# Second pass of a graph layer: four row blocks per tile split into f16 halves and turned by DMA

## The chip, the cores and the metric

The kernel runs on one core of one Trainium2 chip. The metric is the device time of one execution in microseconds (us). Before the change the median of 3 runs is 3122.97 us (3122.68 to 3125.07).

## What is computed

10000 rows of 1024 f32 values go through a layer norm, a graph convolution over 2500 edges, a linear attention mix with 16 heads of 64, and a small gated feed-forward with 8 experts in 2 groups, top 2. Cut to what matters:

```
xn = layernorm(x)
x  = x + gnn(xn) + mix(xn)
x  = x + ffn(layernorm(x))
gnn: h = xn @ W.T + b; out[i] = sum over edges (i, j), self loop included, of norm * h[j]
mix: q, k, v = per-head products; phi = elu(.) + 1
     ctx = (phi_q @ (phi_k.T @ v)) / (phi_q . sum(phi_k) + eps); ctx @ Wo
ffn: shared = swiglu(f @ w_in.T) @ w_out.T; h = swiglu(f @ w1.T)
     softmax over 2 groups, softmax over the chosen group's 4 experts, top 2 weights w
     out = shared + sum over experts e of (h * w[e]) @ w2[e].T
```

## The kernel before

The rows are cut into 79 tiles of 128 rows (the last has 16). A first pass goes over all tiles for layer norm statistics, for phi_k.T @ v and the sum of phi_k over all rows, and for the edge sums, which are gathered and scattered into a table in memory, `agg_rows`. A middle part folds v's weights and Wo into one matrix M (`m_hi`, `m_lo` in `mreg`). The second pass, `walk2`, has all that the change touches. It loads a tile of x (`xin`) and of `agg_rows` (`gin`) and makes, in f32 rows: `xn`, the normalised tile; y, which is `xn` weighted and added to `gin`; phi, the ELU of q = xn @ Wq; a, which is phi times ksum, normalised per head; after `mix` the sum `xp`; and `xn2`, its layer norm.

TensorE wants the row blocks turned, with columns on partitions, and split into an f16 high and low half, so that three f16 products stand in for one f32 product. Before the change each of xn, y, a and xn2 is turned by TensorE (`turn2`, L892, eight 128x128 transposes into two PSUM banks); ScalarE copies the banks to the f16 high half (`high`, L671, two halves of 512 columns) and VectorE subtracts for the low half (`low`, L1265, two halves). `mix` (L903) is 96 products of 512 columns per tile in eight parts of twelve: for each half of the output columns y's two parts and then a's two. GpSimd computes the power -0.5 of the variance and the product of phi with the reciprocal z (L551). VectorE's `mixed` (L1272) takes a half of mix out of PSUM, adds x and the bias row times `rowsum` (L1282) and takes statistics. `gate_in` and `gate_out` (L1287, L1304) are a chain of 27 small VectorE operations, each waiting for the one before, with one ScalarE exponential between them.

The order on each engine is written out by hand: `walk2` runs `step(t)` on every engine, and a step works on several tiles at once: t in mix, n = t + 1 in x, q, y and a, p = t - 1 in xn2, the router and the gate, o = t - 2 in the feed-forward output. Engines wait for each other through counting semaphores. SP issues two loads and one store per step. The buffers xin, gin and xp have three slots.

## Time and profile before

| | us |
|---|---|
| median of 3 runs | 3122.97 |
| span of the profiled execution, first to last instruction | 3108.2 |
| TensorE busy | 2935.3 |
| VectorE busy | 2381.0 |
| ScalarE busy | 1211.9 |
| GpSimd busy | 367.1 |

The profiled execution's span is 14.8 us under the median; the rest lies before the first and behind the last instruction. Busy times are sums over the whole span and the passes differ, so a share is read within one stretch. TensorE's products are pipelined: one is listed with 0.38 us, and the next starts 0.22 us after it, so the distance of starts is what a product costs.

### The profile page before, as it was taken

The page shows a single profiled execution, that of the slowest core. Times are in us where ns is not written, and L with a number is a line of the kernel's source. Part 1 is how long each engine was busy: PE and PEld are TensorE (multiplying, and loading weights), DVE is VectorE, ACT ScalarE, POOL GpSimd, SP SyncE. Part 2 cuts the span into 40 slices and gives each one's busy share as a digit, 9 for nine tenths or more (in the row PEclk, how much of TensorE's full clock was granted, in tenths as well). Part 3 has the DMA queues.
Part 4 walks back from the last instruction along what each step waited for, and adds up shares of the span by engine and source line. Part 5 has one row for each costly group of instructions (what it writes and reads, how often), then busy time and mean ns, then how long its engine had stood idle before and what let it go on. Part 6 is the DMA issues. An engine that isn't in the chain of part 4 may idle for free.

```text
span 3108.2 us, 55762 instructions
## 1 busy us (share of the span) xinstructions
PE 2935.3 (94%) x18982; PEld 1927.2 (62%) x18982; DVE 2381.0 (77%) x5480; ACT 1211.9 (39%) x2058; POOL 367.1 (12%) x516
## 2 busy tenths in 40 slices
PE   5888888789999999999999999999999999999997
PEld 4877777646565656565666565656565656565664
DVE  6676677667878787878787878787878787878786
ACT  1777767543333333333333333333333333333331
POOL 2133333100000000000000000000000000000000
PEclk9899999899999999999999999999999999999999
DMA  9964444401111111111111111111111111111100
GB/s 313 351 211 131 131 127 134 150 14 62 41 61 41 61 41 61 41 61 41 61 41 61 41 61 41 61 41 61 44 58 46 56 42 60 53 49 54 48 30 22
DMA packets 79380, 241.28 MB, mean 78 GB/s; under 512 B 21422, under 2 KB 21422, under 8 KB 79096
## 3 DMA queue, kind: packets, MB, share of 16 engines
q1 hardware_dynamic: 62792, 176.87, 15.9%
q10 hardware_dynamic: 10672, 41.94, 3.4%
q0 software_dynamic: 5760, 20.97, 3.3%
q14 instruction: 131, 1.07, 0.1%
q8 instruction: 25, 0.41, 0.1%
HBM read 146.38 MB, written 93.39 MB: 77 GB/s over the span
## 4 chain that ended last, share of the span: by engine, by line
PE 65%; DVE 17%; DMA 7%; issue 6%; ACT 4%; POOL 1%; DVEq 0%; ACTq 0%; POOLq 0%; SPq 0%
PE ps L920 12%; PE ps L918 12%; PE ps L921 12%; PE ps L899 6%; PE ps L927 4%; PE ps L928 4%; PE ps L929 4%; DMA agg_rows<-xn,e_idx 4%; DMA xn<-in_x_dram,e_dst 3%; DVE zreg L1282 2%; PE ps L842 2%; DVE zreg L1270 2%; PE ps L958 1%; DVE zreg L1279 1%; ACT phi L698 1%
## 5 line engine op out<-in xcount | busy, mean ns | idle before, releaser
L918 PE MATMUL ps<-w_hi,zreg 128*128 128x512 f16 x1264 | 479.8, 380 | 0.0
L920 PE MATMUL ps<-w_lo,zreg 128*128 128x512 f16 x1264 | 479.8, 380 | 0.0
L921 PE MATMUL ps<-w_hi,zreg 128*128 128x512 f16 x1264 | 479.7, 380 | 0.0
L918 PE MATMUL ps<-mreg,zreg 128*128 128x512 f16 x1264 | 479.1, 379 | 0.0
L920 PE MATMUL ps<-mreg,zreg 128*128 128x512 f16 x1264 | 479.1, 379 | 0.0
L921 PE MATMUL ps<-mreg,zreg 128*128 128x512 f16 x1264 | 479.1, 379 | 0.0
L674 ACT ACTIVATE zreg<-ps,sc 128x512 f16<-128x512 f32 x316 | 200.1, 684 | 422.6 <-PE ps L899 422.6
L1373 DVE SCALAR_TENSOR_TENSOR phi<-ps,sc,phi 128x512 f32<-128x512 f32 x158 | 118.6, 751 | 256.8 <-ACT phi L702 256.8
L698 ACT ACTIVATE phi<-ps,sc 128x512 f32<-128x512 f32 x158 | 107.2, 678 | 471.0 <-PE ps L929 471.0
L551 POOL TENSOR_TENSOR phi<-phi,z 128x1024 f32<-128x1024 f32 x79 | 150.3, 1902 | 1142.3 <-DVE z L1390 1142.3
L1270 DVE SCALAR_TENSOR_TENSOR zreg<-ps,sc,zreg 128x512 f16<-128x512 f32 x316 | 221.4, 742 | 8.9 <-ACT zreg L674 6.0
L842 PE MATMUL ps<-wkb,phi 128*128 128x128 f32 x1264 | 159.5, 280 | 70.8 <-DVE mreg L1157 68.9
L921 PEld LDWEIGHTS ps<-w_hi,zreg 128*128 128x128 f16 x1264 | 123.9, 98 | 149.5 <-issue 0.8
L921 PEld LDWEIGHTS ps<-mreg,zreg 128*128 128x128 f16 x1264 | 123.7, 98 | 149.1
L1282 DVE SCALAR_TENSOR_TENSOR zreg<-wkb,rowsum,zreg 128x512 f32<-128x512 f32 x158 | 198.6, 1257 | 15.8
L920 PEld LDWEIGHTS ps<-w_lo,zreg 128*128 128x128 f16 x1264 | 123.9, 98 | 132.6 <-issue 0.7
L918 PEld LDWEIGHTS ps<-w_hi,zreg 128*128 128x128 f16 x1264 | 123.9, 98 | 130.8 <-issue 0.8
L920 PEld LDWEIGHTS ps<-mreg,zreg 128*128 128x128 f16 x1264 | 123.7, 98 | 123.2
L918 PEld LDWEIGHTS ps<-mreg,zreg 128*128 128x128 f16 x1264 | 123.7, 98 | 121.7 <-issue 0.3
L842 PEld LDWEIGHTS ps<-wkb,phi 128*128 128x128 f32 x1264 | 149.0, 194 | 78.0 <-issue 74.5
L713 ACT ACTIVATE exb<-exb 128x73 f32<-128x73 f32 x79 | 21.0, 265 | 434.8 <-DVE exb L1300 434.8
L546 POOL TENSOR_TENSOR mv<-mv,mhalf 128x1 f32<-128x1 f32 x79 | 42.7, 540 | 1164.8 <-DVE mv L1345 1164.8
(263 smaller groups left out, 6182.7 us busy)
## 6 DMA issues: line engine op xcount, KB each, us to landing
xreg<-in_x_dram SPq DMA_DIRECT2D x156, 512.0 KB, 3.3
greg<-agg_rows SPq DMA_DIRECT2D x78, 512.0 KB, 4.1
out_dram<-zreg SPq DMA_DIRECT2D x78, 512.0 KB, 2.6
agg_rows<-zreg ACTq DMA_DIRECT2D x10, 2048.0 KB, 15.0
agg_rows<-zreg ACTq DMA_DIRECT2D x16, 1024.0 KB, 5.5
zreg<-in_L_gnn_W_dram SPq DMA_DIRECT2D x1, 4096.0 KB, 14.3
agg_rows<-zreg ACTq DMA_DIRECT2D x1, 4096.0 KB, 13.4
zreg<-in_L_mix_Wo_dram SPq DMA_DIRECT2D x2, 1536.0 KB, 7.8
```

The lines of the kernel that those rows point to most:

```text
L551: pool.tensor_tensor(p3, p3, z16[:, :, None].to_broadcast([P, H, DH]), ALU.mult)\
L674: act.activation(dest[:, h * CH:(h + 1) * CH, :].rearrange("p c n -> p (c n)"), bank(h), ACT.Copy, scale=scale).then_inc(done, 1)
L698: act.activation(e, bank(2 + h), ACT.Relu, scale=q_ninv).then_inc(q_chain, 1)
L842: mm = pe.matmul(wide(2 + h, P, c), x1T[:, h * CH + c, :], wkbd[:, h * CH + c, :], start=True, stop=True)
L899: mm = pe.transpose(wide(h, P, c), what[:, (h * CH + c) * P:(h * CH + c + 1) * P], ident[:, :])
L918: pe.matmul(bank(4 + h), hi[:, c, :], u_hi[:, c, cols], start=(quarter == 0 and c == 0), stop=False)
L920: pe.matmul(bank(4 + h), hi[:, c, :], u_lo[:, c, cols], start=False, stop=False)
L921: mm = pe.matmul(bank(4 + h), lo[:, c, :], u_hi[:, c, cols], start=False, stop=(quarter == 3 and c == C - 1))
L927: pe.matmul(o, l_hi, r_hi, start=start, stop=False)
L928: pe.matmul(o, l_hi, r_lo, start=False, stop=False)
L1270: dve.scalar_tensor_tensor(o, bank(h), scale, g, ALU.mult, ALU.subtract).then_inc(done, 1)
L1282: dve.scalar_tensor_tensor(x_, bias_b[:, cols], rowsum[:, bass.ds(t.n, 1)], x_, ALU.mult, ALU.add)\
```

## The change

Within the second pass the turning leaves TensorE. Each of xn, y, a and xn2 is split while it still lies in rows: the f16 high half by ScalarE in one copy of 1024 columns, the low half by a subtraction of 1024 columns, on GpSimd for xn and a, on VectorE for y and xn2. The two halves stand side by side (`xs`, `ys`, `as_`, `ns`, each 128 x 2048 f16), and one DMA on SP's queue turns both (`dma_start_transpose` into `xT`, `yT`, `aT`, `nT`). There is one buffer of each, where y and a had three slots. `mix` takes all of y (parts 0 to 3) and then all of a (parts 4 to 7). The factor 1024 goes into the normalising scale of xn, and a's scale into z. The bias row times `rowsum` is made by ScalarE (`bias`) and added to x by GpSimd ahead of `mixed`, whose bias step goes. The steps' order is rearranged, and `walk2` starts one step earlier.

```diff
-        parts = zreg[:, 0:6 * D].bitcast(F16).rearrange("p (s k c n) -> p s k c n", s=RING, k=4, c=C)
-        yT_hi, yT_lo, aT_hi, aT_lo = [[parts[:, s, k] for s in range(RING)] for k in range(4)]
+        parts = zreg[:, 0:6 * D].bitcast(F16)
+        yT, aT = [parts[:, 2 * k * D:2 * (k + 1) * D].rearrange("p (k c n) -> p k c n", k=2, c=C) for k in range(2)]
+        xs, ys, as_, ns = [parts[:, 2 * k * D:2 * (k + 1) * D].rearrange("p (k n) -> p k n", k=2)
+                           for k in range(2, 6)]
...
+                p, o, n, m = t - 1, t - 2, t + 1, t + 2
+                if ahead:
+                    until(mix_read, count_of(p, 2, 2))
+                    until(y_lo, count_of(p, 1, 1))
                     if t.base == 0:
                         sp.wait_ge(mid_pe, 5)
-                    load2(t + 2)
-                if (t - 2).within(NT):
-                    sp.wait_ge(out_ready, count_of(t - 2, 2, 2))
-                    r, n = rows_of(t - 2)
-                    sp.dma_start(out[r, :], xp[(t - 2).slot][0:n, :]).then_inc(stored[(t - 2).slot], 16)
+                    load2(m)
+                if post:
+                    until(n_hi, count_of(p, 1, 1))
+                    until(n_lo, count_of(p, 1, 1))
+                    until(fin_done, count_of(o, 1, 1))
+                    sp.dma_start_transpose(nT[:, :, :, :].rearrange("p k c n -> p (k c) n"),
+                                           ns.rearrange("p k n -> p (k n)")).then_inc(n_turned, 16)
+                if prep:
+                    until(y_hi, count_of(n, 1, 1))
+                    until(y_lo, count_of(n, 1, 1))
+                    until(y_mixed, count_of(t, 1, 1))
+                    sp.dma_start_transpose(yT.rearrange("p k c n -> p (k c) n"),
+                                           ys.rearrange("p k n -> p (k n)")).then_inc(y_turned, 16)
+                if ahead:
+                    until(x_hi, count_of(m, 1, 1))
+                    until(x_lo, count_of(m, 1, 1))
+                    until(q_done, count_of(n, 2, 2))
+                    sp.dma_start_transpose(xT[:, :, :, :].rearrange("p k c n -> p (k c) n"),
+                                           xs.rearrange("p k n -> p (k n)")).then_inc(x_turned, 16)
+                if last:
+                    until(out_ready, count_of(o, 2, 2))
+                    r, rows = rows_of(o)
+                    sp.dma_start(out[r, :], xp[o.slot][0:rows, :]).then_inc(stored[o.slot], 16)
+                if prep:
+                    until(a_hi, count_of(n, 1, 1))
+                    until(a_lo, count_of(n, 1, 1))
+                    until(mix_done, count_of(t, 2, 2))
+                    sp.dma_start_transpose(aT.rearrange("p k c n -> p (k c) n"),
+                                           as_.rearrange("p k n -> p (k n)")).then_inc(a_turned, 16)
...
+                if p.within(NT):
+                    pool.wait_ge(ln2_chain, count_of(p, 3, 3))
                     pool.tensor_tensor(mv2[:, 1:2], mv2[:, 1:2], mhalf[:, 0:1], ALU.pow).then_inc(rstd2_ready, 1)
-                if (t + 1).within(NT):
-                    n = t + 1
+                if m.within(NT):
+
+                    pool.wait_ge(x_hi, count_of(m, 1, 1))
+                    pool.tensor_tensor(xs[:, 1, :], xn[:, :], xs[:, 0, :], ALU.subtract).then_inc(x_lo, 1)
+                if n.within(NT):
                     pool.wait_ge(z_chain, count_of(n, 4, 4))
                     p3 = phi[:, :].rearrange("p (h d) -> p h d", d=DH)
                     pool.tensor_tensor(p3, p3, z16[:, :, None].to_broadcast([P, H, DH]), ALU.mult)\
                         .then_inc(a_ready, 1)
+                if m.within(NT):
+
+                    pool.wait_ge(bias_ready, count_of(m, 1, 1))
+                    pool.tensor_tensor(xin[m.slot], xin[m.slot], biased, ALU.add).then_inc(xb_ready, 1)
+                if n.within(NT):
+                    pool.wait_ge(a_hi, count_of(n, 1, 1))
+                    pool.wait_ge(a_ready, count_of(n, 1, 1))
+                    pool.tensor_tensor(as_[:, 1, :], phi[:, :], as_[:, 0, :], ALU.subtract).then_inc(a_lo, 1)
...
+                act.wait_ge(xn_ready, count_of(t, 1, 1))
+                wait(act, x_turned, count_of(t - 1, 16, 16))
+                act.activation(xs[:, 0, :], xn[:, :], ACT.Copy).then_inc(x_hi, 1)
+
+            def bias(t):
+
+                wait(act, xb_ready, count_of(t - 1, 1, 1))
+                act.activation(biased, bias_b[:, :], ACT.Copy, scale=rowsum[:, bass.ds(t.n, 1)])\
+                   .then_inc(bias_ready, 1)
...
+                if post:
+                    act.wait_ge(xn2_ready, count_of(p, 1, 1))
+                    wait(act, n_turned, count_of(o, 16, 16))
+                    act.activation(ns[:, 0, :], xn2[:, :], ACT.Copy, scale=LN_SCALE).then_inc(n_hi, 1)
+                if prep:
+                    elu(n, 0)
+                    act.wait_ge(y_ready, count_of(n, 1, 1))
+                    wait(act, y_turned, count_of(t, 16, 16))
+                    act.activation(ys[:, 0, :], gin[n.slot], ACT.Copy, scale=s_y).then_inc(y_hi, 1)
+                    elu(n, 1)
+                if last:
+                    act.wait_ge(h_turned, count_of(o, 1, 1))
                     wait(act, ffn_done, count_of(t - 3, 2, 2))
+                    act.activation(hwT_hi[:, :, :].rearrange("p c n -> p (c n)"), ps[:, 1, 0:2 * P], ACT.Copy)\
                        .then_inc(h_hi, 1)
+                    act.activation(sh3T[:, :], ps[0:3 * HID, 1, 2 * P:3 * P], ACT.Copy).then_inc(h_hi, 1)
+                if ahead:
+                    normalise(m)
+                    bias(m)
+                if prep:
+                    act.wait_ge(a_ready, count_of(n, 1, 1))
+                    wait(act, a_turned, count_of(t, 16, 16))
+                    act.activation(as_[:, 0, :], phi[:, :], ACT.Copy).then_inc(a_hi, 1)
+                if post:
                     act.wait_ge(gate_chain, count_of(p, GATE_N, GATE_EXP))
                     act.activation(exb[:, :], exb[:, :], ACT.Exp).then_inc(gate_exp, 1)
...
+                side, h, first = part // 4, part // 2 % 2, part % 2 == 0
+                if part == 0:
+                    pe.wait_ge(y_turned, count_of(t, 16, 16))
+                    if t.base == 0:
+                        pe.wait_ge(m_lo_done, 2 * C)
+                if side == 0 and first:
                     wait(pe, mix_read, count_of(t - 1, 2, h + 1))
+                if part == 4:
+                    pe.wait_ge(a_turned, count_of(t, 16, 16))
+                l, u_hi, u_lo = (yT, w_hi, w_lo) if side == 0 else (aT, m_hi, m_lo)
                 cols = slice(h * HALF, (h + 1) * HALF)
+                for c in range(0 if first else CH, CH if first else C):
+                    pe.matmul(bank(4 + h), l[:, 0, c, :], u_hi[:, c, cols], start=(side == 0 and c == 0),
                               stop=False)
+                    pe.matmul(bank(4 + h), l[:, 0, c, :], u_lo[:, c, cols], start=False, stop=False)
+                    mm = pe.matmul(bank(4 + h), l[:, 1, c, :], u_hi[:, c, cols], start=False,
+                                   stop=(side == 1 and c == C - 1))
+                if part == 3:
+                    mm.then_inc(y_mixed, 1)
+                if side == 1 and not first:
                     mm.then_inc(mix_done, 1)
...
+            do(dve.reciprocal(a_inv, s_a))
+            dve.wait_ge(mv_kept, NT)
+            do(dve.tensor_scalar(mvt[:, :, :], mvt[:, :, :], LN_SCALE, None, ALU.mult))
+            do(dve.tensor_scalar(dis2[:, :], dis2[:, :], 1.0 / LN_SCALE, None, ALU.mult))
...
             def mixed(t, h):
 
                 cols = slice(h * HALF, (h + 1) * HALF)
                 x_ = xp[t.slot][:, cols]
                 dve.wait_ge(mix_done, count_of(t, 2, h + 1))
-                if t.i is not None or t.turn >= 1:
-                    dve.wait_ge(stored[t.slot], t.turn * 16)
+                if h == 0:
+                    dve.wait_ge(xb_ready, count_of(t, 1, 1))
+                    if t.i is not None or t.turn >= 1:
+                        dve.wait_ge(stored[t.slot], t.turn * 16)
                 dve.scalar_tensor_tensor(x_, bank(4 + h), t_inv, xin[t.slot][:, cols], ALU.mult, ALU.add)\
                    .then_inc(mix_read, 1)
                 dve.wait_ge(mix_read, count_of(t, 2, h + 1))
-                dve.scalar_tensor_tensor(x_, bias_b[:, cols], rowsum[:, bass.ds(t.n, 1)], x_, ALU.mult, ALU.add)\
-                   .then_inc(xp_ready, 1)
-                dve.wait_ge(xp_ready, count_of(t, 2, h + 1))
                 return dve.bn_stats(stats2[:, h, :], x_)
...
+                    dve.wait_ge(xn_ready, count_of(n, 1, 1))
                     dve.wait_ge(g_loaded[n.slot], n.turn * 16 + 16)
                     dve.scalar_tensor_tensor(gin[n.slot], xn[:, :], dis2[:, bass.ds(n.n, 1)], gin[n.slot],
                                              ALU.mult, ALU.add).then_inc(y_ready, 1)
+                if post:
+                    dve.wait_ge(rstd2_ready, count_of(p, 1, 1))
+                    wait(dve, n_lo, count_of(o, 1, 1))
+                    dve.tensor_scalar(xn2[:, :], xp[p.slot][:, :], mv2[:, 0:1], mv2[:, 1:2], ALU.subtract,
+                                      ALU.mult).then_inc(xn2_ready, 1)
+                    dve.wait_ge(n_hi, count_of(p, 1, 1))
+                    dve.scalar_tensor_tensor(ns[:, 1, :], xn2[:, :], LN_SCALE, ns[:, 0, :], ALU.mult,
+                                             ALU.subtract).then_inc(n_lo, 1)
+
+                def phi_q(h):
+
+                    cols = slice(h * HALF, (h + 1) * HALF)
+                    dve.wait_ge(qexp_done, count_of(n, 2, h + 1))
+                    dve.scalar_tensor_tensor(phi[:, cols], bank(2 + h), q_inv, phi[:, cols], ALU.mult, ALU.max)\
+                        .then_inc(elu_ready, 1)
+
+                if prep:
+                    phi_q(0)
+                    dve.wait_ge(y_hi, count_of(n, 1, 1))
+                    dve.scalar_tensor_tensor(ys[:, 1, :], gin[n.slot], s_y, ys[:, 0, :], ALU.mult,
+                                             ALU.subtract).then_inc(y_lo, 1)
+                    phi_q(1)
...
-                    dve.tensor_scalar(z16[:, :], z16[:, :], Z_EPS, None, ALU.add).then_inc(z_chain, 1)
+                    dve.tensor_scalar(z16[:, :], z16[:, :], Z_EPS, a_inv, ALU.add, ALU.mult).then_inc(z_chain, 1)
                     dve.wait_ge(z_chain, count_of(n, 4, 3))
                     dve.reciprocal(z16[:, :], z16[:, :]).then_inc(z_chain, 1)
-                if now:
-                    mixed(t, 0)
-                if prep:
-                    low(n, y_hi, y_lo, yT_hi[n.slot], yT_lo[n.slot], s_y)
+                if last:
+                    for h in range(2):
+                        x_ = xp[o.slot][:, h * HALF:(h + 1) * HALF]
+                        dve.wait_ge(ffn_done, count_of(o, 2, h + 1))
+                        dve.tensor_tensor(x_, bank(6 + h), x_, ALU.add).then_inc(out_ready, 1)
                 if post:
                     gate_in(p)
                     gate_out(p)
-                if prep:
-                    low(n, a_hi, a_lo, aT_hi[n.slot], aT_lo[n.slot], s_a)
+                if now:
+                    mixed(t, 0)
```

On GpSimd, one turn of the second pass, before (`phi`, `z` as above; `mv` holds the variance; ISA rows are register work):

```order
L546 TENSOR_TENSOR mv<-mv,mhalf 128x1
L549 ISA
L551 TENSOR_TENSOR phi<-phi,z 128x1024
L545 ISA
L546 TENSOR_TENSOR mv<-mv,mhalf 128x1
```

and after (`zreg` holds the f16 halves, `xreg` the x tiles, `wvbd` the bias rows):

```order
L581 TENSOR_TENSOR mv<-mv,mhalf 128x1
L584 REGISTER_ALU
L585 TENSOR_TENSOR zreg<-xn,zreg 128x1024
L587 ISA
L589 TENSOR_TENSOR phi<-phi,z 128x1024
L594 TENSOR_TENSOR xreg<-xreg,wvbd 128x1024
L596 REGISTER_ALU
L598 TENSOR_TENSOR zreg<-phi,zreg 128x1024
L580 ISA
```

One operation over whole rows has become four: x's low half, a, x plus bias, a's low half.

On VectorE, from z to the first operations of the gate, before:

```order
L1390 RECIPROCAL z<-z 128x16
L1279 SCALAR_TENSOR_TENSOR zreg<-ps,sc,xreg 128x512
L1282 SCALAR_TENSOR_TENSOR zreg<-wkb,rowsum,zreg 128x512
L1285 BN_STATS stats<-zreg 128x6
L1270 SCALAR_TENSOR_TENSOR zreg<-ps,sc,zreg 128x512 x2
L1292 SCALAR_TENSOR_TENSOR lg<-ps,sc,gbias 128x10
L1293 TENSOR_SCALAR gs<-lg 128x1
L1294 TENSOR_SCALAR gs<-gs 128x1
L1295 SCALAR_TENSOR_TENSOR exb<-gs 128x1
L1296 SCALAR_TENSOR_TENSOR v<-pen_a,gs,pen_b 128x8
L1297 TENSOR_TENSOR v<-v,lg 128x8
```

and after:

```order
L1406 TENSOR_REDUCE z<-phi 128x16
L1409 TENSOR_SCALAR z<-z,sc 128x16
L1411 RECIPROCAL z<-z 128x16
L1416 TENSOR_TENSOR zreg<-ps,zreg 128x512 x2
L1311 SCALAR_TENSOR_TENSOR lg<-ps,sc,gbias 128x10
L1312 TENSOR_SCALAR gs<-lg 128x1
L1313 TENSOR_SCALAR gs<-gs 128x1
L1314 SCALAR_TENSOR_TENSOR exb<-gs 128x1
L1315 SCALAR_TENSOR_TENSOR v<-pen_a,gs,pen_b 128x8
L1316 TENSOR_TENSOR v<-v,lg 128x8
```

`mixed(t,0)`, with L1279 to L1285, has moved behind the gate, y's low half (L1270) has gone from here, and the two additions of the feed-forward output (L1416) stand ahead of the gate.

## Rows read from the trace of the kernel before

**Rows 1.** Stretch 1500 to 2000 us: busy us of each engine, granted clock
```profile
core 0: us, PE busy (x) PEld busy (x) DVE busy (x) ACT busy (x) POOL busy (x), PEclk, DMA share, GB/s
1500.00:2000.00 500.00, 497.44 (x3132) 302.52 (x3131) 398.52 (x897) 166.45 (x292) 39.07 (x32) 1.00 0.13 51
```
**Rows 2.** Line L551, whole span: duration ns min/median/max, first and last start us
```profile
L551 POOL TENSOR_TENSOR phi<-phi,z x79: 1892/1902/1905, 642.7 to 3040.6; 128x1024 f32<-128x1024 f32 x79
```
**Rows 3.** TensorE in order of time: start us, us, engine, line, operation
```profile
1501.28 1.04 PE L899 MATMUL ps<-ident,phi 128*128 128x128 f32 x8
1502.15 0.38 PE L918 MATMUL ps<-mreg,zreg 128*128 128x512 f16 x1
...
1504.74 0.38 PE L918 MATMUL ps<-w_hi,zreg 128*128 128x512 f16 x1
```
**Rows 4.** GpSimd's row operation and VectorE's bias step beside it, in order of time
```profile
1524.29 1.90 POOL L551 TENSOR_TENSOR phi<-phi,z 128x1024 f32<-128x1024 f32 x1 [14.19 <-DVE z L1390]
1524.94 1.80 DVE L1282 SCALAR_TENSOR_TENSOR zreg<-wkb,rowsum,zreg 128x512 f32<-128x512 f32 x1
```
**Rows 5.** First pass: one line's durations on GpSimd, and a stretched one beside VectorE
```profile
L495 POOL TENSOR_TENSOR mv_slot<-mv_slot,mhalf x79: 537/567/991, 104.5 to 578.8; 128x1 f32<-128x1 f32 x79
174.81 0.87 POOL L495 TENSOR_TENSOR mv_slot<-mv_slot,mhalf 128x1 f32<-128x1 f32 x1 [2.53 <-DVE mv_slot L1105]
174.83 0.81 DVE L1205 TENSOR_SCALAR xn<-xn,e_mv,e_sc 128x1024 f32<-128x1024 f32 x1
```
**Rows 6.** VectorE in order of time, one tile of the second pass
```profile
1506.73 0.74 DVE L1279 SCALAR_TENSOR_TENSOR zreg<-ps,sc,xreg 128x512 f32<-128x512 f32 x1
1507.51 0.75 DVE L1282 SCALAR_TENSOR_TENSOR zreg<-wkb,rowsum,zreg 128x512 f32<-128x512 f32 x1
1508.30 0.69 DVE L1285 BATCH_NORM_STATS2 stats<-zreg 128x6 f32<-128x512 f32 x1
...
1509.33 0.15 DVE L1345 TENSOR_SCALAR mv<-mv 128x1 f32<-128x1 f32 x1
...
1510.92 0.81 DVE L1356 TENSOR_SCALAR xn<-zreg,mv 128x1024 f32<-128x1024 f32 x1
1511.64 1.28 DVE L1361 SCALAR_TENSOR_TENSOR greg<-xn,dis,greg 128x1024 f32<-128x1024 f32 x1
...
1521.25 1.21 DVE L1382 SCALAR_TENSOR_TENSOR phi<-phi,ksb 128x1024 f32<-128x1024 f32 x1
...
1523.75 0.17 DVE L1388 TENSOR_SCALAR z<-z 128x16 f32<-128x16 f32 x1
...
1529.84 0.17 DVE L1297 TENSOR_TENSOR v<-v,lg 128x8 f32<-128x8 f32 x1
...
1536.14 1.41 DVE L1270 SCALAR_TENSOR_TENSOR zreg<-ps,sc,zreg 128x512 f16<-128x512 f32 x2
```
**Rows 7.** ScalarE in order of time, one tile of the second pass
```profile
1503.07 1.24 ACT L667 ACTIVATE xn<-xreg,mvt 128x1024 f32<-128x1024 f32 x1
1507.97 0.38 ACT L686 ACTIVATE hwT_hi<-ps 128x256 fp32r<-128x256 f32 x1 [3.66 <-PE ps L942]
...
1508.47 1.08 ACT L674 ACTIVATE xT_hi<-ps 128x512 f16<-128x512 f32 x2
1515.44 0.69 ACT L698 ACTIVATE phi<-ps,sc 128x512 f32<-128x512 f32 x1 [5.89 <-PE ps L929]
...
1517.36 0.67 ACT L698 ACTIVATE phi<-ps,sc 128x512 f32<-128x512 f32 x1
```
**Rows 8.** GpSimd by line: filling a row block; busy us, mean ns, idle before
```profile
L470 POOL MEMSET ksb<- 128x1024 f32 x1 | 1.0, 960 | 0.0
```
**Rows 9.** DMA issues: count, size of each, median us from issue to landing
```profile
out_dram<-zreg SPq DMA_DIRECT2D x78, 512.0 KB, 2.6
...
mreg<-in_L_ffn_w_dram SPq DMA_DIRECT2D x8, 128.0 KB, 4.3
```
**Rows 10.** The last tile: VectorE's xn2 and TensorE's first router product
```profile
3082.22 0.81 DVE L1356 TENSOR_SCALAR xn<-zreg,mv 128x1024 f32<-128x1024 f32 x1 [0.33 <-POOL mv L546]
3088.04 0.23 PE L927 MATMUL ps<-fin_hi,nT_hi 128*128 128x138 f16 x1 [1.63 <-DVE nT_lo L1270]
```

More of the change, by code:

```diff
@@ L355, in walk2 @@
         def walk2(eng, step):
-            for t in range(-1, P2_FIRST):
+            for t in range(-2, P2_FIRST):
                 step(Tile(t))
@@ L677, in _ @@
             act.wait_ge(mid_pe, 3)
             act.wait_ge(mid_dve, MID_ALL)
-            act.wait_ge(mv_kept, NT)
-            normalise(Tile(0))
+            act.wait_ge(bias_loaded, 16)
             def step(t):
-                if (t - 2).within(NT):
-                    act.wait_ge(h_turned, count_of(t - 2, 1, 1))
+                post, last, prep, ahead = [(t + d).within(NT) for d in (-1, -2, 1, 2)]
+                p, o, n, m = t - 1, t - 2, t + 1, t + 2
+                if post:
[10 more added lines that the diff above has]
+                    act.wait_ge(h_turned, count_of(o, 1, 1))
@@ L716, in step @@
-                if (t + 2).within(NT):
-                    normalise(t + 2)
             walk2(act, step)
@@ L889, in _ @@
                           start=True, stop=True).then_inc(m_done, 1)
-            def turn2(t, ready, what, turned, free, free_at):
-                pe.wait_ge(ready, count_of(t, 1, 1))
-                for h in range(2):
-                    if free is not None:
-                        wait(pe, free, free_at(h))
-                    for c in range(CH):
-                        mm = pe.transpose(wide(h, P, c), what[:, (h * CH + c) * P:(h * CH + c + 1) * P],
-                                          ident[:, :])
-                    mm.then_inc(turned, 1)
@@ L935, in step @@
                     mix(t, 0)
-                if last:
-                    pe.wait_ge(gate_chain, count_of(o, GATE_N, GATE_N))
-                    wait(pe, out_ready, count_of(t - 3, 2, 2))
-                    for g in range(NGRP):
-                        pe.transpose(ps[:, 7, g * P:(g + 1) * P],
-                                     hw[:, g * EPG:(g + 1) * EPG, :].rearrange("p e h -> p (e h)"), ident[:, :])
-                    pe.matmul(ps[0:3 * HID, 7, 2 * P:3 * P], sh3[:, :].bitcast(F32), ident[:, :],
-                              start=True, stop=True).then_inc(h_turned, 1)
                 if prep:
```

190 lines of the change are left out of this document (59 added, 131 removed).

## Prediction

> **What bounds the kernel now.** I read the share by stretches first, then the row that repeats once per tile, then the lists of single instructions of one tile. In the steady part of the second pass TensorE is busy 497.44 of 500 us at a granted clock of 1.00, VectorE 398.52, ScalarE 166.45, GpSimd 39.07 [rows 1]. The GpSimd product of phi and z runs once per tile, 79 times, first at 642.7 and last at 3040.6 us: (3040.6 - 642.7) / 78 = 30.74 us per tile [rows 2]. So TensorE sets the pace before, VectorE has some 6 us per tile to spare, and everything that happens to the pace is multiplied by 78.
>
> **What TensorE is relieved of.** One group of eight transposes holds up the next product from 1501.28 to 1502.15, 0.87 us [rows 3]; x, y, a and xn2 have one group each, so 4 x 0.87 = 3.48 us per tile go. If TensorE stayed the bound a tile would take 30.74 - 3.48 = 27.26 us. The 96 products of mix, twelve to a part at 1504.74 - 1502.15 = 2.59 us [rows 3], only change order: y's four parts first, a's four last.
>
> **What the others take on.** Splitting in row layout changes the other engines' work. ScalarE does four whole-row copies to f16 (and one for the bias rows) in place of eight half-row ones out of PSUM. VectorE loses four of its eight low halves outright, does the other four as two whole rows, and loses both bias steps. GpSimd, which had 1.90 us of row work per tile, gets three more whole-row operations: x's low half, x plus bias, a's low half. The work that VectorE loses is not on the path of today; what counts is how the new steps hang together, because they form one ring through the engines:
>
> VectorE mixed(p,1), statistics, y, xn2; ScalarE high half of xn2, the ELU halves with y's high half between them, h, normalise, x's high half; GpSimd x's low half, a, x plus bias, a's low half; VectorE gate, mixed(t,0); and again mixed.
>
> The last link, from GpSimd to VectorE, is no semaphore. It is a lock that the trace shows from both sides. When the GpSimd product ran from 1524.29 to 1526.19, a VectorE operation with two SBUF inputs, begun at 1524.94, took 1.80 us instead of 0.75 and ended 0.55 us after it [rows 4, 6]. And when VectorE ran a 0.81 us row operation from 174.83, a one-column GpSimd operation that else takes 0.54 took 0.87 and ended 0.04 us after it [rows 5]. So one waits for the whole instruction of the other, even where its own is tiny. The gate has three tiny VectorE operations with two SBUF inputs one after another (from L1295 to L1297 before); while GpSimd has work queued, each gets in only between two GpSimd operations.
>
> The Trainium skill, "SBUF — State Buffer", SBUF: two separate sides, says of the port pair that VectorE and GpSimd share that it is held for the full instruction; by that rule the tiny ones are held too, which no run here shows yet, and the ring below stands.
>
> **The ring in numbers**, 0 being the start of mixed(p,1):
> - VectorE: mixed and statistics end at (1509.33 + 0.15 - 1506.73) less the bias step that goes, 1508.30 - 1507.51 = 0.79: 1.96 us [rows 6]. y (1.28) takes its place at once and ends near 3.2; the small GpSimd power for the variance starts beside it and is held up, ending at about 3.5. xn2 0.81: to 4.3.
> - ScalarE, from 4.35: five row operations would be 1.24 each [rows 7]; on the ring are four of them (xn2's, y's, xn's, x's), 4.96, two ELU halves at 1517.36 - 1515.44 = 1.92, 3.84, and h at 1508.47 - 1507.97 = 0.50: 9.30, to 13.65.
> - GpSimd, from 13.70: x's low half p; then a. VectorE comes to z's small scaling at about 14.2 (2.50 us after phi times ksum, 1523.75 - 1521.25), finds x's low half running, and a starts 0.54 us after that ends (1524.29 - 1523.75) [rows 4, 6]; a itself 1.90; then p, p, with the tiny VectorE operations of 0.2 and 0.25 between: 3p + 2.89.
> - VectorE: from L1297 to the end of the gate 1536.14 - 1529.84 = 6.30, mixed(t,0) 0.78 and its statistics 0.69 [rows 6]: 7.77.
>
> Sum: 13.70 + 3p + 2.89 + 7.77 = 24.36 + 3p.
>
> p, a GpSimd operation with two whole rows as inputs, is not in the trace. The nearest row, 1.90, reads one whole row and 16 values spread out [rows 2]; filling a row without reading takes 0.96 [rows 8]. If spread values cost as much as a row, p = 1.90; if they cost nothing, the second row adds 1.90 - 0.96, p = 2.84. I take 2.2, nearer to the row with the same operation and output: 24.36 + 6.6 = 30.96 us. The ends give 30.06 and 32.88; if z's scaling isn't held, 0.5 less.
>
> The Trainium skill, "GPSIMD Engine Reference", Elementwise — side-by-side cycle accounting, gives 4497 ns for two f32 inputs of 2048 columns; half of that is an estimate of 2.25 us, and the sum would be 31.1 us per tile. No run here has that operation.
>
> **The transposes and their queue.** Each moves 512 KB in 2048 pieces of 256 bytes. Bounds: a plain store of 512 KB lands in 2.6 us; the expert weights, 128 KB in 1024 short pieces, in 4.3, so 8.6 for 2048 if the pieces count [rows 9]. I take 4.5, since the size, layout and partitions are the plain store's. That is hidden: x, y and a have over 10 us each, because TensorE does y first and a last. xn2's is the tight one: its low half ends at about 4.3 + 1.24 + 1.28 = 6.9, and TensorE is 27.26 - 10.36 - 1.4 = 15.5 us into its step when it wants it. All four stand on SP's queue with the loads and the store. Queued ahead of the next loads is a's transpose, which waits for the end of mix; the loads are wanted only at 11 us, so 4.5 us there cost nothing. Without that cover each microsecond is paid 78 times.
>
> **Ends of the pass.** In the last tile xn2 starts at 3082.22 and the router's products at 3088.04 [rows 10]: 5.8 us, against 0.81 + 1.24 + 1.28 + 4.5 = 7.8. With as much for the first tile and the extra step I add 5 us.
>
> **The forecast.** 78 x (30.96 - 30.74) = 17, plus 5: the span goes from 3108.2 to 3130. The profiled span is 14.8 us under the median of 3122.97, so 3145 us, 0.7% slower: the removed 3.48 us come back as waiting for the ring. Its own range is 24.36 + 3p at p = 1.90 with z not held, 29.56: 3123 - 92 + 5 = 3036; and at p = 2.84, 32.88: 3123 + 167 + 5 = 3295.
>
> **Rivals.**
> - Faster, TensorE stays the bound. If VectorE's tiny operations slip in beside GpSimd, the gate needs no wait, the ring shrinks by over 4 us and a tile takes 27.26: 3123 - 271 + 5 = 2857. For it: both held rows have a long operation on one side at least, and the tiny VectorE case isn't in them. Against: the one-column operation was held too.
> - Faster, same ring, cheap GpSimd. f16 operands, or spread values that are dear, bring p under 2.1, and the ring is shorter than 30.7. At p = 1.90, 30.06: 3123 - 53 + 5 = 3075.
> - Slower, the queue becomes the bound. Four transposes and three plain issues (some 1.1 us) must fit in a tile. From (30.96 - 1.1) / 4 = 7.5 us each they set the pace. At the upper bound of 8.6: 35.5 us, 3123 + 371 + 5 = 3499. Against: 16 engines take 512 KB in 2.6 us otherwise.
>
> The Trainium skill, "VectorE: DVE Perf Modes", The three transpose paths, gives 1309 ns for one 128x128 block by DMA; sixteen in a row would be 20.9 us, and then this rival would end far beyond 3499. "DMA: Bandwidth & Descriptors", Latency and other measured facts, gives 261 GB/s, 2.0 us for 512 KB, and the queue would be no bound. Nothing in the trace decides between them.
>
> **How the numbers follow.** Ring through GpSimd 0.60: slower 0.34, within 0.2% 0.06, faster 0.20 (the second rival), since 2.1 us for p is near the break-even. TensorE the bound 0.16. Queue the bound 0.19. Other 0.05, of which 0.04 faster. Faster 0.40, same 0.06, slower 0.54; 0.2% is about what a measurement of this kernel tells from no change. The range reaches down to the TensorE-bound case and up to p = 2.84, 2845 to 3300; most of the queue's case is left out.
>
> **What the profile after would show.** Right: TensorE idle some 3 to 4 us per tile before its first y part, waiting for VectorE's mixed(t,0); GpSimd's four row operations back to back; L1314 to L1316 of the new kernel (the three tiny ones) stretched to 1 or 2 us. Wrong: TensorE busy throughout and 27.3 us per tile (no lock); waits on DMA at the router's products or ELU (queue). A granted clock that falls in TensorE's new gaps would make it slower still; nothing of before has such gaps inside the pass.

## The result, and the profile after

| | before | after |
|---|---|---|
| median of 4 runs, us | 3124.02 | 3016.19 |
| span of the profiled execution, us | 3108.2 | 3013.1 |
| mean distance of two tiles (GpSimd's phi times z, 78 distances), us | 30.74 | 29.23 |

The ratio is 0.9655, 95% interval 0.9641 to 0.9668: the changed kernel is 3.5% faster, where the forecast was 0.7% slower. The time lies inside the range, on the other side of no change.

The stretch from 1500 to 2000 us of the changed kernel with its columns (busy time of the engines, granted clock, DMA share, GB/s), as [rows 1] had them of before:

```profile
core 0: us, PE busy (x) PEld busy (x) DVE busy (x) ACT busy (x) POOL busy (x), PEclk, DMA share, GB/s
1500.00:2000.00 500.00, 472.24 (x2749) 258.65 (x2748) 414.23 (x799) 181.94 (x255) 151.67 (x86) 0.98 0.52 124
```

TensorE now idles 27.8 us in these 500, some 1.6 us per tile. The groups of TensorE and VectorE in the same stretch show where: its only wait is for VectorE's `mixed` (L1301), and the small operations of the gate (L1314 to L1316) and z's scaling (L1409) have grown.

```profile
L959 PE MATMUL ps<-w_hi,zreg 128*128 128x512 f16 x272 | 106.3, 391 | 27.8 <-DVE zreg L1301 27.8
```

```profile
L1315 DVE SCALAR_TENSOR_TENSOR v<-pen_a,gs,pen_b 128x8 f32<-128x8 f32 x17 | 37.0, 2177 | 0.6
...
L1409 DVE TENSOR_SCALAR z<-z,sc 128x16 f32<-128x16 f32 x17 | 24.7, 1452 | 0.6
...
L1316 DVE TENSOR_TENSOR v<-v,lg 128x8 f32<-128x8 f32 x17 | 21.7, 1274 | 0.6
...
L1314 DVE SCALAR_TENSOR_TENSOR exb<-gs 128x1 f32<-128x1 f32 x17 | 13.0, 762 | 0.6
```

Before, L1295 to L1297 were these three, with means of 0.16, 0.23 and 0.17 us (L1297 in [rows 6]):

```profile
L1296 DVE SCALAR_TENSOR_TENSOR v<-pen_a,gs,pen_b 128x8 f32<-128x8 f32 x16 | 3.6, 227 | 0.6
...
L1295 DVE SCALAR_TENSOR_TENSOR exb<-gs 128x1 f32<-128x1 f32 x16 | 2.5, 159 | 0.6
```

One tile in order of time (start, length), first GpSimd, then VectorE. GpSimd's L585 makes x's low half, L589 a, L594 x plus bias and L598 a's low half. L1314 ends at 1530.29, where L594 does (1530.27), and L1315 at 1532.37, where L598 does (1532.35); each tiny operation gets through where a GpSimd operation ends. So it is in 35 of the 79 tiles; in 41 the same happens one GpSimd operation earlier, L1314 ends with L589, L1315 with L594, and L1316 is the one that ends with L598, which is why its mean is 1.27 us although it takes 0.17 here.

```profile
1523.51 2.14 POOL L585 TENSOR_TENSOR zreg<-xn,zreg 128x1024 f16<-128x1024 f32 x1 [10.36 <-ACT zreg L718]
1526.05 1.91 POOL L589 TENSOR_TENSOR phi<-phi,z 128x1024 f32<-128x1024 f32 x1 [0.40 <-DVE z L1411]
1527.92 2.35 POOL L594 TENSOR_TENSOR xreg<-xreg,wvbd 128x1024 f32<-128x1024 f32 x1
1530.23 2.12 POOL L598 TENSOR_TENSOR zreg<-phi,zreg 128x1024 f16<-128x1024 f32 x1
```

```profile
1524.24 1.44 DVE L1409 TENSOR_SCALAR z<-z,sc 128x16 f32<-128x16 f32 x1
...
1529.06 0.21 DVE L1312 TENSOR_SCALAR gs<-lg 128x1 f32<-128x1 f32 x1
1529.31 0.15 DVE L1313 TENSOR_SCALAR gs<-gs 128x1 f32<-128x1 f32 x1
1529.50 0.79 DVE L1314 SCALAR_TENSOR_TENSOR exb<-gs 128x1 f32<-128x1 f32 x1
1530.32 2.05 DVE L1315 SCALAR_TENSOR_TENSOR v<-pen_a,gs,pen_b 128x8 f32<-128x8 f32 x1
1532.40 0.17 DVE L1316 TENSOR_TENSOR v<-v,lg 128x8 f32<-128x8 f32 x1
```

So the ring that the prediction described is there, only shorter than forecast; that it is the bound the experiments show. The DMA issues of the changed kernel (count, median us to landing) show the transposes at 4.2 to 4.3 us:

```profile
zreg<-zreg SPq DMA_TRANSPOSE x158, 4.3
xT<-zreg SPq DMA_TRANSPOSE x79, 4.3
nT<-zreg SPq DMA_TRANSPOSE x79, 4.2
```

### The profile page after: what moved, and what is told of

Its sections match the earlier page's. It is cut to its first block, busy times and chain, and to the rows that moved or that the text cites. A ratio compares the mean times of both kernels' runs of the same rounds, so it can differ in the third digit from the quotient of the medians.

```text
span 3013.1 us, 51290 instructions
## 1 busy us (share of the span) xinstructions
PE 2719.9 (90%) x16454; PEld 1664.4 (55%) x16454; DVE 2348.3 (78%) x4851; ACT 1253.4 (42%) x1821; POOL 890.4 (30%) x753
## 4 chain that ended last, share of the span: by engine, by line
DVE 39%; PE 35%; issue 9%; DMA 7%; ACT 7%; POOL 1%; DVEq 1%; ACTq 0%; POOLq 0%; SPq 0%
PE ps L959 6%; PE ps L961 6%; PE ps L962 6%; DVE v L1315 6%; DMA agg_rows<-xn,e_idx 4%; DVE v L1316 3%; PE ps L970 3%; PE ps L972 3%; PE ps L971 3%; DMA xn<-in_x_dram,e_dst 3%; DVE zreg L1301 3%; PE ps L895 2%; DVE exb L1314 2%; DVE z L1409 2%; DVE rec L1331 1%
## 5 line engine op out<-in xcount | busy, mean ns | idle before, releaser
L959 PE MATMUL ps<-w_hi,zreg 128*128 128x512 f16 x1264 | 497.2, 393 | 129.4 <-DVE zreg L1301 121.8
L961 PE MATMUL ps<-w_lo,zreg 128*128 128x512 f16 x1264 | 498.6, 394 | 0.0
L962 PE MATMUL ps<-w_hi,zreg 128*128 128x512 f16 x1264 | 498.1, 394 | 0.0
L748 ACT ACTIVATE zreg<-xn 128x1024 f16<-128x1024 f32 x79 | 83.5, 1057 | 847.2 <-DVE xn L1374 847.2
L585 POOL TENSOR_TENSOR zreg<-xn,zreg 128x1024 f16<-128x1024 f32 x79 | 169.5, 2146 | 850.9 <-ACT zreg L718 850.9
L895 PE MATMUL ps<-wkb,phi 128*128 128x128 f32 x1264 | 167.6, 289 | 71.1 <-DVE mreg L1182 69.2
L767 ACT ACTIVATE zreg<-phi 128x1024 f16<-128x1024 f32 x79 | 83.5, 1057 | 280.2 <-POOL phi L589 280.2
L895 PEld LDWEIGHTS ps<-wkb,phi 128*128 128x128 f32 x1264 | 156.5, 202 | 78.1 <-issue 74.6
L594 POOL TENSOR_TENSOR xreg<-xreg,wvbd 128x1024 f32<-128x1024 f32 x79 | 186.0, 2354 | 0.0
L1377 DVE SCALAR_TENSOR_TENSOR zreg<-xn,zreg 128x1024 f16<-128x1024 f32 x79 | 96.8, 1225 | 93.1 <-ACT zreg L748 93.1
L598 POOL TENSOR_TENSOR zreg<-phi,zreg 128x1024 f16<-128x1024 f32 x79 | 168.1, 2128 | 1.2 <-ACT zreg L767 1.2
```

What stands on the lines that cost most here:

```text
L585: pool.tensor_tensor(xs[:, 1, :], xn[:, :], xs[:, 0, :], ALU.subtract).then_inc(x_lo, 1)
L594: pool.tensor_tensor(xin[m.slot], xin[m.slot], biased, ALU.add).then_inc(xb_ready, 1)
L598: pool.tensor_tensor(as_[:, 1, :], phi[:, :], as_[:, 0, :], ALU.subtract).then_inc(a_lo, 1)
L895: mm = pe.matmul(wide(2 + h, P, c), x1T[:, h * CH + c, :], wkbd[:, h * CH + c, :], start=True, stop=True)
L959: pe.matmul(bank(4 + h), l[:, 0, c, :], u_hi[:, c, cols], start=(side == 0 and c == 0), stop=False)
L961: pe.matmul(bank(4 + h), l[:, 0, c, :], u_lo[:, c, cols], start=False, stop=False)
```

## Experiments

Theory: the ring through ScalarE, GpSimd and VectorE's gate sets the pace, with the lock as its last link. Rivals: TensorE itself is the pace and the stretched operations only fill its wait; VectorE's relief is what was won; SP's queue sets the pace; the order y first, a last is what hides the transposes. All times below are medians of 4 runs beside a kernel before of 3118 to 3122 us on the same chip, so ratios are compared.

**x plus bias out of the gate's stretch.** GpSimd adds the bias rows one step later, after xn2, where it idles:

```diff
+                if n.within(NT):
+                    if p.within(NT):
+                        pool.wait_ge(xn2_ready, count_of(p, 1, 1))
+                    pool.wait_ge(bias_ready, count_of(n, 1, 1))
+                    pool.tensor_tensor(xin[n.slot], xin[n.slot], biased, ALU.add).then_inc(xb_ready, 1)
                 if m.within(NT):
                     pool.wait_ge(x_hi, count_of(m, 1, 1))
...
-                if m.within(NT):
-                    pool.wait_ge(bias_ready, count_of(m, 1, 1))
-                    pool.tensor_tensor(xin[m.slot], xin[m.slot], biased, ALU.add).then_inc(xb_ready, 1)
```

> GpSimd's addition of x and the bias rows is taken out of the stretch beside the gate: it is done one step later, as soon as xn2 is out, when GpSimd otherwise idles. Ring theory (the chain through the three small gate operations that wait for GpSimd sets 29.23 us per tile): 2.35 us leave the ring, it falls to 26.9, under TensorE's own 27.3 or so, so 27.3 to 27.5 us per tile and 2865 to 2880 us. Rival (TensorE with its lower clock and its start gaps is the pace itself, and the stretched gate operations only fill its wait): 3005 to 3020. Queue rival (SP's transposes set the pace): 3016.

Measured: 2831.5 us, ratio 0.9081 (0.9065 to 0.9096). TensorE in the same stretch of this kernel, its row for phi times z, and two groups of VectorE:

```profile
1500.00:2000.00 500.00, 500.00 (x2983) 280.46 (x2982) 426.49 (x862) 200.46 (x281) 167.67 (x92) 1.00 0.57 135
```

```profile
L594 POOL TENSOR_TENSOR phi<-phi,z x79: 1900/1902/2802, 654.3 to 2758.1; 128x1024 f32<-128x1024 f32 x79
```

```profile
L1378 DVE SCALAR_TENSOR_TENSOR zreg<-xn,zreg 128x1024 f16<-128x1024 f32 x19 | 44.9, 2363 | 22.6 <-ACT zreg L749 22.6
...
L1316 DVE SCALAR_TENSOR_TENSOR v<-pen_a,gs,pen_b 128x8 f32<-128x8 f32 x19 | 4.3, 226 | 0.7
```

(2758.1 - 654.3) / 78 = 26.97 us per tile, TensorE busy 500 of 500 at a clock of 1.00. The time is below the 2865 to 2880 us expected, because 27.3 us had been taken for TensorE's own pace. The same GpSimd work, moved, gives 2.26 us per tile; the gate's L1316 (L1315 of the changed kernel) is back at 0.23, and the operation that is now held, xn2's low half, 2.36 in place of 1.23, costs nothing. TensorE's own pace is thus 26.97 (27.19 in the mean of 69 distances in the middle of the pass, where the changed kernel has 29.50), and it was not the pace of the changed kernel. The work is the same; only its place differs.

**The gate without two SBUF inputs.** GpSimd is left alone; the three tiny operations get an operand in PSUM, or a one-column operand as a scalar:

```diff
...
+            pen_p, v8p = ps[:, 1, 400:408], ps[:, 1, 408:416]
+            do(dve.tensor_copy(pen_p, pen_a[:, :]))
...
-                do(dve.scalar_tensor_tensor(exb[:, 0:1], gs[:, 0:1], -1.0, gs[:, 0:1], ALU.mult, ALU.min))
-                do(dve.scalar_tensor_tensor(v8[:, :], pen_a[:, :], gs[:, 1:2], pen_b[:, :], ALU.mult, ALU.add))
-                do(dve.tensor_tensor(v8[:, :], v8[:, :], lg[:, NGRP:], ALU.add))
+                do(dve.tensor_scalar(exb[:, 0:1], gs[:, 0:1], -1.0, gs[:, 0:1], ALU.mult, ALU.min))
+                do(dve.scalar_tensor_tensor(v8p, pen_p, gs[:, 1:2], pen_b[:, :], ALU.mult, ALU.add))
+                do(dve.tensor_tensor(v8[:, :], v8p, lg[:, NGRP:], ALU.add))
```

> GpSimd's work and its place stay as they are. The three small gate operations get one operand from PSUM, or a one-column operand as a scalar, in place of two SBUF tensors. Ring theory with the lock: they take 0.2 us each whatever GpSimd does, some 2.4 us leave the ring, TensorE becomes the bound at 27.3 to 27.5 us per tile: 2865 to 2880 us. If the gate waits for GpSimd in another way than by its two SBUF operands, they stay stretched and the time stays at 3016. Queue rival: 3016.

Measured: 2899.5 us, ratio 0.9297 (0.9282 to 0.9313), 27.80 us per tile. One tile of VectorE, and GpSimd beside it:

```profile
1509.86 0.21 DVE L1318 TENSOR_SCALAR exb<-gs 128x1 f32<-128x1 f32 x1
1510.11 0.23 DVE L1319 SCALAR_TENSOR_TENSOR ps<-ps,gs,pen_b 128x8 f32<-128x8 f32 x1
1510.38 0.17 DVE L1320 TENSOR_TENSOR v<-ps,lg 128x8 f32<-128x8 f32 x1
1510.58 0.16 DVE L1321 TENSOR_REDUCE gs<-v 128x1 f32<-128x8 f32 x1
1510.78 1.48 DVE L1322 TENSOR_SCALAR exb<-v,gs 128x8 f32<-128x8 f32 x1
1512.29 0.29 DVE L1323 TENSOR_SCALAR exb<-ps,sc 128x64 f32<-128x64 f32 x1
1512.98 1.38 DVE L1334 TENSOR_SCALAR rec<-exb 128x65 f32<-128x65 f32 x1 [0.41 <-ACT exb L770]
```

```profile
1509.88 2.35 POOL L594 TENSOR_TENSOR xreg<-xreg,wvbd 128x1024 f32<-128x1024 f32 x1
1512.18 2.13 POOL L598 TENSOR_TENSOR zreg<-phi,zreg 128x1024 f16<-128x1024 f32 x1
```

The three run at 0.17 to 0.23 while GpSimd works: what held them was their operands, and no semaphore. The gain is 1.43 us per tile and not the full 2.26 of the experiment above, because the next ones are held in their place: L1322 (8 columns) until 1512.26, where L594 ends, and L1334 (65 columns) until 1514.36, where L598 ends at 1514.31. They have one SBUF tensor each. Operations of one column with one SBUF tensor (L1318 here, L1312 and L1313 above) pass freely. TensorE is still not the bound here: it is busy 488.15 of the 500 us and waits for `mixed`. The Trainium skill, "SBUF — State Buffer", SBUF: two separate sides, names two kinds of VectorE operation that need the shared port pair: one with two SBUF inputs, against a GpSimd operation that reads SBUF, and one in a mode that uses two ports. The trace agrees with the first kind (L1314 0.79 and L1315 2.05 us in the tile of the changed kernel); that operations with one SBUF tensor are held for the second reason (1.38 and 1.48 us here) is not shown, as no run tells the mode of an operation.

**One GpSimd operation more.** a's low half is subtracted twice:

```diff
...
+                    pool.tensor_tensor(as_[:, 1, :], phi[:, :], as_[:, 0, :], ALU.subtract).then_inc(a_twice, 1)
+                    pool.wait_ge(a_twice, count_of(n, 1, 1))
                     pool.tensor_tensor(as_[:, 1, :], phi[:, :], as_[:, 0, :], ALU.subtract).then_inc(a_lo, 1)
```

> GpSimd subtracts a's low half twice, 2.13 us more beside the gate in every step. Ring theory: plus 2.13 to 2.3 us per tile, 31.4 to 31.5, 3182 to 3195 us. Rival (TensorE's own pace, GpSimd has 50 per cent idle): within 1.6 us per tile of slack nothing, at most 0.6 us per tile: 3016 to 3065. Queue rival: 3016.

Measured: 3141.8 us, ratio 1.0069 (1.0052 to 1.0085), 30.96 us per tile: 1.73 more, against 2.13 to 2.3 of the theory and at most 0.6 of the rivals. (GpSimd was idle 70 per cent of the stretch in the changed kernel, 151.67 busy of 500, and not 50.) The groups of VectorE from 1500 to 2000 us show the missing 0.4:

```profile
L1318 DVE SCALAR_TENSOR_TENSOR v<-pen_a,gs,pen_b 128x8 f32<-128x8 f32 x16 | 33.8, 2111 | 0.6
L1321 DVE TENSOR_SCALAR exb<-v,gs 128x8 f32<-128x8 f32 x16 | 29.4, 1837 | 0.6
...
L1319 DVE TENSOR_TENSOR v<-v,lg 128x8 f32<-128x8 f32 x16 | 10.2, 637 | 0.6
```

In the last GpSimd operation it is now L1321 that is held, two steps further down the gate (three in the tiles where L1319 is not held); the steps passed by and its own work are done before the end. In the mean of 69 tiles in the middle of the pass, the time from the end of x's high half to the end of a's low half is 2.21 us longer than in the changed kernel, and the way from there to the next mixed(p,1) 0.55 shorter: 1.66. ScalarE's part is 0.08 longer, for which no run shows a reason; with it the sum is 1.74.

**ScalarE's copy twice.** x's high half is copied twice:

```diff
...
+                act.activation(xs[:, 0, :], xn[:, :], ACT.Copy).then_inc(x_twice, 1)
+                act.wait_ge(x_twice, count_of(t, 1, 1))
                 act.activation(xs[:, 0, :], xn[:, :], ACT.Copy).then_inc(x_hi, 1)
```

> The changed kernel with ScalarE's copy of x's high half made twice, 1.06 us more in every step on an engine that is busy 36 per cent of the time. Ring theory: ScalarE's copy stands between xn2 and GpSimd on the ring, so 1.06 to 1.2 us per tile more, 30.6 to 30.7 us, 3100 to 3110 us. Rival (only GpSimd and VectorE are tied to each other; ScalarE has slack): 3016 us.

Measured: 3062.2 us, ratio 0.9818 (0.9802 to 0.9835), 29.86 us per tile: 0.63 more. Between the two forecasts, so both were too simple. The rows of one tile, of ScalarE, GpSimd and VectorE:

```profile
1511.55 1.06 ACT L719 ACTIVATE zreg<-xn 128x1024 f16<-128x1024 f32 x1
1512.64 1.06 ACT L721 ACTIVATE zreg<-xn 128x1024 f16<-128x1024 f32 x1
```

```profile
1513.78 2.14 POOL L586 TENSOR_TENSOR zreg<-xn,zreg 128x1024 f16<-128x1024 f32 x1 [11.50 <-ACT zreg L721]
1515.88 1.90 POOL L590 TENSOR_TENSOR phi<-phi,z 128x1024 f32<-128x1024 f32 x1
```

```profile
1513.40 0.23 DVE L1412 TENSOR_SCALAR z<-z,sc 128x16 f32<-128x16 f32 x1
```

The copy adds 1512.64 - 1511.55 = 1.09. But x's low half now starts so late that z's scaling is through before it (0.23 in place of 1.44), and a follows after 1515.88 - 1513.78 = 2.10 in place of 1526.05 - 1523.51 = 2.54. 1.09 - 0.44 = 0.65. ScalarE, busy 36% of the stretch, is on the ring, and z's hold is worth 0.44 us per tile.

**The bias step back on VectorE.** `mixed` adds the bias row times `rowsum` again, as before the change; `bias` and GpSimd's addition go:

```diff
...
-                    pool.tensor_tensor(xin[m.slot], xin[m.slot], biased, ALU.add).then_inc(xb_ready, 1)
...
-                    bias(m)
...
+                dve.scalar_tensor_tensor(x_, bias_b[:, cols], rowsum[:, bass.ds(t.n, 1)], x_, ALU.mult, ALU.add)\
+                   .then_inc(xp_ready, 1)
```

> The bias step goes back to VectorE (two half rows of 0.79 us in mixed, as before the change); ScalarE's bias rows and GpSimd's addition go. Ring theory: minus 2.35 us of GpSimd, plus 0.78 and 0.79 of VectorE on the ring: 28.45 us per tile, 2955 us. If relief of VectorE were what the change gained: plus 1.57 us per tile, 3139 us. Queue rival: 3016.

Measured: 2942.0 us, ratio 0.9439 (0.9423 to 0.9455), 28.37 us per tile: 0.86 less, against 0.78. The size agrees, the way does not. VectorE and GpSimd in one tile:

```profile
1525.36 0.23 DVE L1315 SCALAR_TENSOR_TENSOR v<-pen_a,gs,pen_b 128x8 f32<-128x8 f32 x1
...
1526.98 1.67 DVE L1330 TENSOR_SCALAR rec<-exb 128x65 f32<-128x65 f32 x1 [0.41 <-ACT exb L766]
```

```profile
1526.47 2.12 POOL L595 TENSOR_TENSOR zreg<-phi,zreg 128x1024 f16<-128x1024 f32 x1 [1.17 <-ACT zreg L763]
```

With the addition gone GpSimd waits 1.17 us for ScalarE's copy of a; the three tiny operations pass in that gap, and a later one, L1330, is held. In the mean of 69 tiles GpSimd's part of the ring is 1.11 us shorter where 2.35 was expected, the part behind it 0.60 shorter, and the part from mixed(p,1) to xn2 0.82 longer: the expected size came out by luck, of misses that cancel. TensorE no longer waits before y but 1.1 us per tile at the feed-forward products, for `hwT` and `sh3T`. That VectorE's relief was the whole gain is ruled out: with two more steps on VectorE it is faster. What the relief is worth alone is not shown, as the same edit takes the addition from GpSimd. It may be worth something: the early addition, which leaves these steps off VectorE, is 1.40 us per tile faster than this kernel.

**A fifth transpose.** xn2's halves are turned a second time into a buffer that nothing reads:

```diff
...
+                    until(d_turned, count_of(o, 16, 16))
+                    sp.dma_start_transpose(dT[:, :, :, :].rearrange("p k c n -> p (k c) n"),
+                                           ns.rearrange("p k n -> p (k n)")).then_inc(d_turned, 16)
...
```

> The changed kernel with a fifth transpose of 512 KB per tile: xn2's halves are turned a second time, into a buffer that nothing reads, right behind the first. Ring theory: the queue has room (four transposes occupy SP's issue 1.7 to 2.2 us each of 29.5, and land 4.3 us after issue), so 29.5 us per tile and 3010 to 3025 us. Queue rival: one transpose more in a full queue is a fifth more of its time, at least 1.9 us per tile, 3160 us or more.

Measured: 3018.5 us, ratio 0.9668 (0.9652 to 0.9685): no difference to 0.9655 (0.9641 to 0.9668). The queue has room.

**mix in the old order**, in the changed kernel and in the one with the early x plus bias:

```diff
-                side, h, first = part // 4, part // 2 % 2, part % 2 == 0
+                h, side, first = part // 4, part // 2 % 2, part % 2 == 0
...
-                if part == 4:
+                if part == 2:
                     pe.wait_ge(a_turned, count_of(t, 16, 16))
...
-                if part == 3:
+                if part == 5:
                     mm.then_inc(y_mixed, 1)
```

> The changed kernel with mix in the order of before: for each half of the output columns y, then a. Ring theory: the ring does not pass through mix's order. y's buffer comes free 22 us into TensorE's step instead of 12, its transpose lands at about 26.7, x's at 28.6, a's 5 us into the next step where it is wanted at 7.2; all are in time for a step of 29.5 us: 3010 to 3030 us. Rival (y first and a last is what hides the transposes): 1 to 4 us per tile more, 3095 us or more.

> The same old order of mix in the kernel with the early x plus bias addition, which runs at TensorE's own 27.2 us per tile and took 2831 us. By the same sum y's transpose lands 26.7 us into a step of 27.2, half a microsecond before it is wanted, x's at 28.6 where it is wanted at 29.8: 2831 to 2845 us. Rival (the order hides the transposes): 1 to 4 us per tile more, 2910 us or more.

Measured: 3014.2 us, ratio 0.9653 (0.9636 to 0.9669), and 2841.0 us, ratio 0.9101 (0.9085 to 0.9116). In the changed kernel the order is worth nothing. At TensorE's own pace the tiles are 27.04 us apart against 26.97; the intervals of the ratios overlap, so more than 0.2 us per tile is ruled out (0.9116 - 0.9065 of 3120 us, by 78) and a smaller effect stays open.

**Both cures together:** the early x plus bias and the gate with PSUM operands, the two edits above.

> The early x plus bias addition and the three gate operations with an operand in PSUM together. If TensorE is the bound once the ring is under 27.2 us per tile, the second cut buys nothing more: 2825 to 2837 us. If VectorE's waits for GpSimd still set the pace there, up to 0.9 us per tile less, down to 2760 us.

Measured: 2837.5 us, ratio 0.9092 (0.9077 to 0.9108), no difference to 0.9081: TensorE is the bound. The early x plus bias alone is the fastest version measured, with no difference to both cures together: 9.2% faster than before and 5.9% faster than the changed kernel (0.9081 / 0.9655).

## Why the prediction was wrong

**Right: the ring, its link and its bound.** TensorE idles before y, GpSimd's last three operations stand back to back, L1314 to L1316 are stretched; the first two experiments show that it is the lock, and that TensorE would run at its own pace without it. TensorE's idle time is some 1.6 us per tile, where the sign named in advance was 3 to 4: the ring is 1.46 us shorter than forecast, and part of the rest passes at a lower clock (0.98 in the mean of the stretch).

**Right within 0.3 us: what TensorE is relieved of.** The early x plus bias shows TensorE's own pace, 26.97 against the forecast of 27.26: what left TensorE was worth 30.74 - 26.97 = 3.77 and not 3.48 us (30.97 - 27.19 = 3.78 in the middle of the pass).

**Right: p, the transposes, the queue.** p measured 2.14, 2.35 and 2.12, mean 2.20, where 2.2 was taken. That the mean fits so closely is luck, as 2.2 was a choice between 1.90 and 2.84, and the three differ among themselves. The estimate of 2.25 from the Trainium skill, "GPSIMD Engine Reference", Elementwise — side-by-side cycle accounting, holds for two f32 inputs within 0.1 (2.35). A transpose lands after 4.3, taken 4.5, and a fifth one costs nothing.

**Wrong: the other terms of the ring.** The step that failed is "The ring in numbers": its terms for ScalarE and GpSimd, 9.35 and 9.54 us with the hand-overs, measured 8.74 and 8.91, and the whole ring 29.58 in place of 30.96. The rows of VectorE's start of mixed(p,1), of xn2 and of the next mixed(p,1), and ScalarE's first and last copy of the same tile:

```profile
1510.57 0.73 DVE L1301 SCALAR_TENSOR_TENSOR zreg<-ps,sc,xreg 128x512 f32<-128x512 f32 x1
...
1513.89 0.81 DVE L1374 TENSOR_SCALAR xn<-zreg,mv 128x1024 f32<-128x1024 f32 x1
...
1540.15 0.73 DVE L1301 SCALAR_TENSOR_TENSOR zreg<-ps,sc,xreg 128x512 f32<-128x512 f32 x1
```

```profile
1514.81 1.06 ACT L748 ACTIVATE zreg<-xn 128x1024 f16<-128x1024 f32 x1 [10.88 <-DVE xn L1374]
...
1522.38 1.06 ACT L718 ACTIVATE zreg<-xn 128x1024 f16<-128x1024 f32 x1
```

| part of the ring, with the hand-over before it | forecast | one tile measured |
|---|---|---|
| VectorE, mixed(p,1) to the end of xn2 | 4.30 | 1514.70 - 1510.57 = 4.13 |
| ScalarE, to the end of x's high half | 9.35 | 1523.44 - 1514.70 = 8.74 |
| GpSimd, to the end of a's low half | 9.54 | 1532.35 - 1523.44 = 8.91 |
| VectorE, to the next mixed(p,1) | 7.77 | 1540.15 - 1532.35 = 7.80 |
| sum | 30.96 | 29.58 |

In the mean of 69 tiles in the middle of the pass the four parts are 4.12, 8.72, 8.92 and 7.74, in sum 29.49.

- ScalarE, 0.61 too long: a copy from SBUF rows to f16 takes 1.06 (y's 1.13), where the f32 row operations of 1.24 [rows 7] were taken for all; and an instruction starts up to 0.1 before the listed end of the one ahead. The Trainium skill, "ScalarE: Activation LUTs", What ACT_TABLE_LOAD costs, has both: 186 ns and 0.833 per column, 93 ns more for each scale or bias that is a column of SBUF, and an overlap of 93 ns; estimates from it are 1.04, 1.13 and 1.23 us for 1024 columns. The trace agrees (1.06, 1.13 and 1.23), and the prediction had not drawn on it.
- GpSimd, 0.63 too long: its four operations are 8.52 in sum, and 8.50 was forecast. The gaps were not: 0.40 for z's scaling against 0.54, and none for the two tiny operations, for which 0.2 and 0.25 stood. GpSimd starts its next operation 0.04 before the listed end of the one ahead and the tiny one is through beside it.
- VectorE, 0.17: the small power was forecast to be held behind y until 3.5. It was so in a few tiles; xn2 waited for it 7 times in 79. Its row (min, median and max in ns):

```profile
L581 POOL TENSOR_TENSOR mv<-mv,mhalf x79: 548/548/1561, 687.1 to 2983.3; 128x1 f32<-128x1 f32 x79
```

**Wrong: what the ring was compared with.** 30.74 is a mean over 78 distances, and the first two are short while the stages fill, before and after the change (before: 663.00 - 642.72 = 20.28 and 688.75 - 663.00 = 25.75; after: 18.05 and 20.95). The mean of 69 distances in the middle is 30.97 before and 29.50 after, 0.23 and 0.27 above the means of all. A ring of 30.96 should have been held against 30.97: compared like with like, the sum itself said no change, not 0.22 slower. Nor was TensorE quite alone in setting the pace before: two of three distances there are 30.72 or 30.73, and every third is 31.36 to 31.64, where TensorE waits for VectorE's `hwT_lo` (L1348; 25 waits of 0.65 us in the mean). That 30.74 is so close to the tile without that wait is chance.

The account: 78 x 1.46 of ring terms is 114 us, 78 x 0.27 of the comparison 21. At the ends 10 us were lost and not 5: 3016.19 - 3124.02 = -108, against 78 x (29.23 - 30.74) = -118. The profiles agree: from GpSimd's last copy of the first pass to the first phi times z it is 63.1 us before and 70.0 after, and from the last phi times z to the end 67.6 and 71.8. 114 + 21 - 5 = 130, less 1 because the median of before is now 3124.02 and was 3122.97; the forecast of 3145 was 129 us above the result. The forecast margin was 0.22 us per tile, and the sum was off by 1.46; the sign hung on terms that the prediction had not bounded. Only p had been.

**The own range.** Its lower end, 3036, came from p = 1.90 and a free z. The result, 3016, lies below it with p as forecast. Hand-overs and lengths that have rows only for neighbours (a copy out of PSUM for one out of SBUF) want bounds as much as an operation that has no row.

## What to carry to other kernels

Where a chain runs through several engines, its length decides and no busy share: ScalarE and GpSimd, busy 36 and 30% of the stretch, were both on it. Before work is given to an idle engine, look at what its neighbour does in the same microseconds; the same 2.35 us addition cost 2.26 us per tile beside the gate, and nothing after xn2. If a sum of 15 terms comes out within 1% of the old pace, the forecast is "about the same", whatever its sign.
